# Counting semaphores in the fused cross-attention and linear-pair stage

### Which function is being tuned?

```python
# layer 2, cross attention over 64 context rows of each sequence, weights rounded to a grid
qp, kp, vp = xn @ quantise(Wq) + bq, ctx @ quantise(Wk) + bk, ctx @ quantise(Wv) + bv
x = x + softmax(qp @ kp.T / sqrt(256)) @ vp
# layer 3, a linear pair, one pair of weights for each of 8 groups (here: sequences) of 512 rows
h1 = xn @ W1[g].T + b1[g]            # 256 -> 1024
x = x + h1 @ W2[g].T + b2[g]         # 1024 -> 256
# layer 4 begins: rms norms, rows rounded to 8 bits, gate weights to -1, 0, 1; then the best 2 of 8
gate_logits = bitlinear(rmsnorm(layernorm(x)), gate_w)
```

### What was edited?

Every semaphore that tells of a job's last read counts up over the whole stage. It is raised by the eviction itself, no longer by a drain behind it, and serves both the readers of the data and TensorE's claim of the bank. A table made at build time gives for each job the semaphore and the count that free its bank; TensorE waits for that count and takes nothing off. Readers wait for a growing count as well. At the end of the stage TensorE sets all these semaphores back. The eight bank semaphores, the ones for used weights and biases, and the second one for the exponentials are gone. The drains between dependent instructions on one engine stay. Cut to its core:

```diff
-        free = [sem(f"free{i}") for i in range(BANKS)]
+        av_added, back_added = sem("av_added"), sem("back_added")
+        read_by = {"c0": pre_out, ..., "rows": rows_out, "scores": less_top, "pT": pT_out, "w2T": w2T_out,
+                   "f_rows": f_out, "av": av_added, "gates": logits_made, "outT": outT_out, "pair": pair_out,
+                   "counts": places_made, "back": back_added, "wT": wT_out, "gate_rows": r_out}
+        total, freed, last_in = {done: 0 for done in read_by.values()}, {}, {}
+        for job in early + in_order:
+            done, bank = (read_by[job], early_bank[job]) if isinstance(job, str) else (read_by[job[0]], bank_of[job])
+            total[done] += 1
+            freed[job] = last_in.get(bank)
+            last_in[bank] = (done, total[done])
...
 # SyncE: the weights of sequence g
                     if g >= 2:
-                        sp.wait_ge(w_used, 1)
-                        sp.sem_inc(w_used, -1)
+                        sp.wait_ge(pair_out, DC * (g - 1))
...
 # TensorE
-                def take(bank):
-                    pe.wait_ge(free[bank], 1)
-                    pe.sem_inc(free[bank], -1)
+                def take(job):
+                    if freed[job] is not None:
+                        pe.wait_ge(*freed[job])
...
                 def turn_weights(b):
-                    pe.wait_ge(exp_pe, 1)
-                    pe.sem_inc(exp_pe, -1)
-                    take(bank)
+                    pe.wait_ge(exp_made, b + 1)
+                    take(("pT", b))
...
                 def values(b, i):
                     if i == 0:
-                        pe.wait_ge(pT_out, 1)
-                        pe.sem_inc(pT_out, -1)
-                    take(bank)
+                        pe.wait_ge(pT_out, b + 1)
+                    take(("av", b, i))
...
-                for bank in range(BANKS):
-                    take(bank)
+                for done, n in list(total.items()) + [(rows_made, B), (f_made, B), (exp_made, B), (r_made, B)]:
+                    pe.wait_ge(done, n)
+                    pe.sem_inc(done, -n)
...
 # ScalarE: rows_turned_out, f_rows_out, weights_out, wT_turned, outputs_out, gate_rows_out and early_out likewise
                 def w2_out(g, i):
                     act.wait_ge(w2T_full, 1)
                     act.sem_inc(w2T_full, -1)
                     nc.scalar.activation(w2T[:, 2 * i:2 * i + 2, :].rearrange("p c h -> p (c h)"), ps[:, bank, :],
-                                         ACT.Copy).then_inc(free[bank], 1)
-                    act.drain().then_inc(w2T_out, 1)
+                                         ACT.Copy).then_inc(w2T_out, 1)
...
                 def pair_turned(g, m):
                     nc.scalar.activation(bias[:, g % 2, m:m + 1], ps[:, bank, D:D + 1], ACT.Identity,
-                                         bias=b2_col[:, g * DC + m:g * DC + m + 1]).then_inc(free[bank], 1)
-                    act.drain().then_inc(pair_out, 1)
-                    if m:
-                        act.sem_inc(w_used, 1)
-                        act.sem_inc(b1_used, 1)
+                                         bias=b2_col[:, g * DC + m:g * DC + m + 1]).then_inc(pair_out, 1)
...
 # normalise, f_normalise and experts_rows: the last of four raises the semaphore
-                    act.drain().then_inc(rows_made, 1)
+                    last.then_inc(rows_made, 1)
...
                 def powers(b):
-                    act.wait_ge(less_top, 1)
-                    act.sem_inc(less_top, -1)
+                    act.wait_ge(less_top, b + 1)
-                    act.drain().then_inc(exp_pe, 1)
-                    act.drain().then_inc(exp_dve, 1)
+                    act.drain().then_inc(exp_made, 1)
...
                 def quantise(b):
                     nc.scalar.activation(g_r[:].rearrange("p t d -> p (t d)"), a.rearrange("p t d -> p (t d)"), ACT.Identity,
-                                         bias=minus_up[:])
-                    act.drain().then_inc(r_made, 1)
-                    act.drain().then_inc(a_used, 1)
+                                         bias=minus_up[:]).then_inc(r_made, 1)
...
 # VectorE: less_maximum, f_statistics and the values' additions lose the drain that told of them
-                                            ALU.subtract).then_inc(free[bank], 1)
-                    dve.drain().then_inc(less_top, 1)
+                                            ALU.subtract).then_inc(less_top, 1)
```

More of the change, by code:

```diff
@@ L1266, in middle @@
         r_made, r_turned, r_out, gates_full = (semg(n) for n in ("r_made", "r_turned", "r_out", "gates_full"))
-        a_used = semg("a_used")
+        gw_read, gwT_made, logits_made, places_made = (semg(n) for n in ("gw_read", "gwT_made", "logits_made", "places_made"))
         loaded, b_loaded = lasting("loaded"), lasting("b_loaded")
-        w_loaded, w_used, b1_used = [sem("w_loaded0"), sem("w_loaded1")], sem("w_used"), sem("b1_used")
+        w_loaded = [sem("w_loaded0"), sem("w_loaded1")]
         over = AcrossMax(core, ctx, "c_over", 3, 6, 7)
-        free = [sem(f"free{i}") for i in range(BANKS)]
+        av_added, back_added = sem("av_added"), sem("back_added")
         w_round, v_made = sem("w_round"), sem("v_made")
@@ L1276, in middle @@
         normed, rows_made, rows_turned, rows_out = (sem(n) for n in ("normed", "rows_made", "rows_turned", "rows_out"))
-        sc_full, less_top, exp_pe, exp_dve = (sem(n) for n in ("sc_full", "less_top", "exp_pe", "exp_dve"))
+        sc_full, less_top, exp_made = (sem(n) for n in ("sc_full", "less_top", "exp_made"))
         pT_full, pT_out, av_full = sem("pT_full"), sem("pT_out"), sem("av_full")
@@ L1316, in middle @@
         bank_of = {job: n % BANKS for n, job in enumerate(in_order)}
+        read_by = {"c0": pre_out, "c1": pre_out, "cols": cols_out, "gw": gw_read, "wq": pre_out, "k0": pre_out, "k1": pre_out,
+                   "wk0": pre_out, "wk1": pre_out, "bk": pre_out, "gwT": gwT_made, "scores0": less_top,
+                   **{f"v{i}": v_made for i in range(B // 2)}, **{f"rows{b}{c}": rows_out for b in range(2) for c in range(DC)},
+                   "rows": rows_out, "scores": less_top, "pT": pT_out, "w2T": w2T_out, "f_rows": f_out, "av": av_added,
+                   "gates": logits_made, "outT": outT_out, "pair": pair_out, "counts": places_made, "back": back_added,
+                   "wT": wT_out, "gate_rows": r_out}
+        total, freed, last_in = {done: 0 for done in read_by.values()}, {}, {}
[4 more added lines that the diff above has]
+            last_in[bank] = (done, total[done])
         with nc.Block() as block:
@@ L1380, in turn_rows, with rows @@
                     last.then_inc(done, 1)
-                def rows(b, c, bank):
+                def rows(b, c, job):
+                    bank = early_bank[job] if b < 2 else bank_of[job]
                     if c == 0:
-                        pe.wait_ge(rows_made, 1)
-                        pe.sem_inc(rows_made, -1)
-                    take(bank)
+                        pe.wait_ge(rows_made, b + 1)
+                    take(job)
                     turn_rows(lambda t: xn[:, t, c * P:(c + 1) * P], bank, rows_turned)
@@ L1392, in f_rows, with scores @@
                     if c == 0:
-                        pe.wait_ge(f_made, 1)
-                        pe.sem_inc(f_made, -1)
+                        pe.wait_ge(f_made, b + 1)
                     bank = bank_of["f_rows", b, c]
-                    take(bank)
+                    take(("f_rows", b, c))
                     turn_rows(lambda t: f_xn[:, t, c * P:(c + 1) * P], bank, f_turned)
-                def scores(b, bank):
-                    pe.wait_ge(rows_out, DC)
-                    pe.sem_inc(rows_out, -DC)
-                    take(bank)
+                def scores(b, job):
+                    bank = early_bank[job] if b == 0 else bank_of[job]
+                    pe.wait_ge(rows_out, DC * (b + 1))
+                    take(job)
                     for t in range(TT):
@@ L1436, in turn_w2 @@
                         pe.sem_inc(w_loaded[g % 2], -32)
-                    take(bank)
+                    take(("w2T", g, i))
                     for j in range(2):
@@ L1448, in pair @@
                     if m == 0:
-                        pe.wait_ge(w2T_out, 4)
-                        pe.sem_inc(w2T_out, -4)
+                        pe.wait_ge(w2T_out, 4 * (g + 1))
                         pe.wait_ge(b1_set, 1)
                         pe.sem_inc(b1_set, -1)
-                    take(bank)
+                    take(("pair", g, m))
                     for c in range(FC):
@@ L1460, in turn_pair @@
                     bank = bank_of["wT", g]
-                    pe.wait_ge(pair_out, 2)
-                    pe.sem_inc(pair_out, -2)
-                    take(bank)
+                    pe.wait_ge(pair_out, DC * (g + 1))
+                    take(("wT", g))
                     for c in range(DC):
@@ L1472, in outputs @@
```

(116 more changed lines are left out.)

37 lines of the change are left out of this document (10 added, 27 removed).

### What did one profiled run look like?

One profiled execution on the slowest core, in us unless ns is written; L12 is line 12 of the kernel. 1 busy time (PEld: TensorE's weight loads), 2 busy tenths in 40 slices (PEclk: granted clock), 3 DMA queues, 4 the chain that ended last, 5 costly groups with the idle time before them and its releaser, 6 DMA issues. The chain is left out here.

```text
span 2059.0 us, 40496 instructions
## 1 busy us (share of the span) xinstructions
PE 1648.9 (80%) x13396; PEld 1068.9 (52%) x13396; DVE 1485.0 (72%) x3082; ACT 1251.1 (61%) x2330; POOL 886.8 (43%) x863
## 2 busy tenths in 40 slices
PE   3889999999999999999579988313464698896777
PEld 1456656565666656566357766213232366664333
DVE  6877777788778778878544657686683677776865
ACT  2767767677676767767233667636586444444745
POOL 0656656666665666667300000018342455652000
PEclk9999999999999999999867988755676799997899
DMA  6223232323232322323121212046102412221001
GB/s 206 58 55 71 62 66 58 70 59 70 58 67 59 65 63 58 70 58 71 32 85 58 94 54 83 32 141 213 56 31 62 111 34 41 31 31 21 1 17 67
DMA packets 171126, 135.70 MB, mean 66 GB/s; under 512 B 82259, under 2 KB 153782, under 8 KB 170678
## 3 DMA queue, kind: packets, MB, share of 16 engines
q1 hardware_dynamic: 165558, 118.59, 22.5%
q0 software_dynamic: 5376, 14.69, 3.6%
HBM read 61.92 MB, written 12.58 MB: 36 GB/s over the span
## 5 line engine op out<-in xcount | busy, mean ns | idle before, releaser
L708 DVE TENSOR_REDUCE a_top<-ps 128x2 f32<-128x1024 f32 x256 | 313.2, 1223 | 164.6 <-DVEq L707 164.6
L916 POOL TENSOR_TENSOR a_ops<-a_ident_down,a_top 64x256 f16<-64x256 f32 x256 | 264.8, 1034 | 344.1 <-DVE a_top L708 333.4
L598 ACT ACTIVATE a_p_hi<-ps 128x512 f16<-128x512 f32 x512 | 311.9, 609 | 98.6 <-ACTq L596 98.4
L599 ACT ACTIVATE a_probs<-ps 128x512 f32<-128x512 f32 x512 | 316.6, 618 | 0.0
L927 POOL TENSOR_TENSOR a_p_lo<-a_probs,a_p_hi 128x1024 f16<-128x1024 f32 x128 | 276.0, 2157 | 29.2 <-ACT a_probs L599 11.0
L494 PE MATMUL ps<-a_v_hi,a_p_hi 128*128 128x65 f16 x2048 | 199.9, 195 | 3.2 <-PEq L487 3.2
L497 PE MATMUL ps<-a_v_lo,a_p_hi 128*128 128x64 f16 x2048 | 200.0, 193 | 0.0
L498 PE MATMUL ps<-a_v_hi,a_p_lo 128*128 128x65 f16 x2048 | 199.9, 194 | 0.0
L494 PEld LDWEIGHTS ps<-a_v_hi,a_p_hi 128*128 128x128 f16 x2048 | 188.1, 98 | 18.0 <-issue 4.1
L474 PE MATMUL ps<-a_ops 128*128 128x512 f16 x512 | 194.7, 380 | 3.1 <-ACT a_probs L599 1.8
L497 PEld LDWEIGHTS ps<-a_v_lo,a_p_hi 128*128 128x128 f16 x2048 | 187.2, 99 | 14.3 <-issue 0.3
(11 more groups left out here) (515 smaller groups left out, 3754.8 us busy)
## 6 DMA issues: line engine op xcount, KB each, us to landing
a_ops<-a_qk SPq DMA_DIRECT2D x384, 128.0 KB, 2.4
f_w<-in_L_ffn_W_dram SPq DMA_DIRECT2D x16, 1024.0 KB, 7.6
a_qd<-a_qk SPq DMA_DIRECT2D x128, 64.0 KB, 2.2
g_stage<-in_L_attn_gp_w_dram SPq DMA_DIRECT2D x8, 1024.0 KB, 6.1
X<-in_x_dram SPq DMA_DIRECT2D x8, 512.0 KB, 9.8
expert_rows<-gate_u SPq DMA_DIRECT2D x8, 512.0 KB, 3.3
g_stage<-in_L_attn_dp_w_dram SPq DMA_DIRECT2D x8, 512.0 KB, 7.3
expert_out<-e_c_out SPq DMA_DIRECT2D x8, 512.0 KB, 2.9
```

What stands on the lines that cost most here:

```text
L598: nc.scalar.activation(p_hi[:, h % 2, k, :], scores, ACT.Exp, bias=PROBS_UP, scale=score_scale)
L599: nc.scalar.activation(probs[:, h % 2, k, :], scores, ACT.Exp, bias=PROBS_UP, scale=score_scale).then_inc(powers_made, 1)
L708: nc.vector.tensor_reduce(top[:, c % 2, 2 * pair:2 * pair + 2], ps[:, ROW:ROW + 2, :], AX.X, ALU.max).then_inc(row_taken, 1)
L916: made = nc.gpsimd.tensor_tensor(ops[other, c % 2, i, B_Q, part * HALF:(part + 1) * HALF].rearrange("p (j q) -> p j q", q=HD), ident_down[ ...
```

### What were the times without the change?

| | |
|---|---|
| median of 3 runs | 2071.5 us (2063.62 to 2077.64) |
| profiled execution, its own time | 2060.68 us |
| its span | 2059.0 us |
| mean granted TensorE clock | 0.895 |
| busy: PE, PEld | 1648.9 us (80%), 1068.9 us (52%) |
| busy: DVE, ACT, POOL | 1485.0 us (72%), 1251.1 us (61%), 886.8 us (43%) |
| instructions: PE, DVE, ACT | 13396, 3082, 2330 |

### Did it help?

The edit saved 0.78% of the run time.

The changed kernel takes 2049.78 us, the median of 13 executions (2037.13 to 2053.25); 13 of the kernel before have a median of 2064.07. The ratio is 0.9922 with an interval of 0.9904 to 0.9939: faster by 0.8%, some 16 us by the ratio and 14.3 us by the medians.

What follows compares the result with a forecast made beforehand. It took ScalarE and TensorE to set the end of the fused stage's steady passes in turn. Gains of 14 us (five passes), 6 (elsewhere) and 4 (clock) made 2071.5 - 24, about 2047 us, between 2030 and 2063 in 8 of 10 cases.

Steps and rivals of the forecast that it cites:

- a drain costs ScalarE about 0.3 us: ScalarE's queue in a steady pass: some twenty drains removed, each about 0.3 us, some ten of them in ScalarE's own stretch.
- the softmax weights come about 3 us sooner in a pass: Steady passes of the fused stage: with some ten drains fewer in ScalarE's own stretch, softmax weights about 3 us sooner.
- TensorE's wait for the pair shrinks by 0.8 us: Steady passes: first wait shrinks by 0.8 us, those of 0.61 and 1.48 go; 2.9 us a pass, five passes, 14 us.
- some 6 us from the prologue, the early passes and the tail: Outside the five steady passes: earlier passes, prologue and tail, where each handover loses a drain, give some 6 us more.
- a higher clock, worth some 4 us: TensorE's clock, 0.83 before: fewer pauses may raise it, worth some 4 us more as an estimate.
- VectorE does not take over: In the fused stage VectorE, busy 17.94 of 30 us, does not come to set the end.
- The rival, a TensorE that is granted less: TensorE's clock 0.70 in place of 0.83: five passes lose 24 us, about 2081 us; slower by over 1% given 0.03.
- The likeliest case named, faster by over 1%: Kernel time: faster by over 1% given 0.56, within 1% 0.41, slower by over 1% 0.03.

### Why was the prediction right on the cause and too high on the gain?

The main cause of the measured outcome, a ratio of 0.9922, is the drains that ScalarE lost in the stretch where TensorE stands for it. With all of ScalarE's lost drains put back and the counting semaphores kept, the kernel took 2066.31 us, ratio 0.9992; with all put back but eight a pass at evictions outside that stretch, 2065.39 us, 0.9999. With no drain put back, but one more semaphore instruction at each of TensorE's claims and counted waits, it stayed at 2049.49 us, 0.9920. So the counting semaphores matter because one increment of the eviction can serve both readers, and the drain can go; their cheaper claims do not show in the time, nor do VectorE's drains, which stayed out in all these runs.

- Forecast: a drain costs ScalarE about 0.3 us, read from evictions 0.79 us apart with a drain and 0.48 without. Right: they now start 0.48 us apart, and with the drains alone put back the stretch of eight took 10.89 us in place of 8.66, 0.28 each. Before the change it took 11.40, and 11.12 in the pass ahead, so up to 0.5 us of what it won came from something else that the change took away; which part is not separated. The page "ScalarE: Activation LUTs" of the Trainium skill, section "Step-by-step: what each stage is for", says that the engine's stages are pipelined and give one element per cycle and lane, 0.833 ns, once full. By that figure 512 columns behind one another are estimated at 427 ns; the trace's 0.48 us lies 0.05 above it. With a drain between, the trace has the next eviction start 0.19 us behind the end of the one before, which takes 0.60.
- Forecast: the softmax weights come about 3 us sooner in a pass. Nearly right: 2.74 us from the pair's second half on.
- Forecast: TensorE's wait for the pair shrinks by 0.8 us and its waits for the normalised rows and for the softmax weights go, 2.9 us in each of five passes, 14 us. This step failed in size, in two ways. The wait for the pair fell from 1.96 to 0.98 us and that for the softmax weights from 1.48 to 0.17, but that for the normalised rows only from 0.61 to 0.51. The clock hides part of it there: from the turned pair to those rows TensorE took 2.92 us in place of 4.28, as the transposes of the weights between ran at full clock; in a pass at full clock in both traces this wait fell from 2.07 to 0.97. In all, a pass at equal clock won 2.0 us (25.90 to 23.90, both at 1.00) or, at 0.82 to 0.83 and against the kernel with the drains put back, 1.5 and 1.8 us. And four passes won it, not five: the last took 31.89 us against 32.10, as TensorE stood there for VectorE's choice of the experts, 7.55 us against 3.34. That makes 6 to 8 us in place of 14.
- Forecast: some 6 us from the prologue, the early passes and the tail. Too much: the traces show some 4 us of shorter waits. Each of the first two passes has 1.1 us less of a wait for the normalised rows. From the stage's first matmul to the turning of the first softmax weights it took 42.6 and 43.0 us in two traces of the changed kernel, against 44.2 before. That did not last to the first turned pair (66.6 and 67.6 us, against 66.9), as TensorE had full clock for some 3 us of it before (1.00 from 1078 to 1080 us) and stayed at 0.50 in these two traces (1074 to 1086 us). From the last turned pair to the last count it took 52.3 us against 52.6.
- Forecast: a higher clock, worth some 4 us; no row stood behind that size. The direction held in the traces: the six passes ahead of the last together took 170.5 us before and 151.9 and 161.7 in two traces of the changed kernel. The waits above add up to 10 to 12 us, so of the 14 to 16 gained 2 to 6 are left for the clock, as an estimate. Executions at like mean clock say the same: of those measured side by side, five of the kernel before and four of the changed one had a mean clock of 0.894 or 0.895, with medians of 2059.78 and 2048.86 us, 10.9 apart. Whether the change raises the clock is not settled. A pass at 0.82 takes nearly 5 us more than at 1.00, and the same kernel showed four full passes of these six in one execution and two in another.
- Forecast: VectorE does not take over. Right in a steady pass, where it is busy 18.37 of 24.30 us; wrong in the last one, as said.
- The rival, a TensorE that is granted less, did not come: no trace of the changed kernel shows a steady pass below 0.82.

The sum was 24 us and the gain is 14 to 16. The predicted 2047 us lies close to the measured 2049.78 partly by luck: the three executions known then had a median of 2071.5 us, and thirteen have 2064.07. The likeliest case named, faster by over 1%, did not come; 0.8% falls in the 0.41 given to within 1%.

What stays open is whether the clock falls because of the pauses. With the drains, it fell from 1.00 to 0.50 in a pass behind pauses of 1.61 and 1.42 us and came back about 10 us later. Filling those two pauses with extra transposes moved the standing to the next wait, 1.36 us, and the clock fell as before. In the changed kernel, filling left four passes of four at 1.00 and a median of 2042.73 us, but one execution without filling showed the same four passes, and the two kernels were not measured side by side. The page "TensorE: Matmul & The Clock Gate" of the Trainium skill, section "A second HAM failure mode: psum-queue depth-cycling", tells of a kernel whose short and frequent idle times between groups of matmuls made the clock swing between its two levels. These traces show the swing within a pass, 1.00 to 0.50 and back; that the pauses make it is not shown here.

### What carries over to other kernels?

A drain that only tells a reader of the data costs its engine the overlap with the next instruction, here 0.3 us at 512 columns; when estimating the gain, count only those that stand ahead of something the bounding engine waits for (of some twenty a pass, eight that did not were worth nothing). Ask of every pass whether another engine sets its end: in the last pass of this stage VectorE did, and it won 0.2 us. Where one eviction must tell two parties, a count that grows over the stage lets one increment serve both. When two traces differ by a pass, compare passes at the same granted clock first: here an apparent 6.6 us a pass (30.9 to 24.3) held only some 2 us of shorter waits.

### What did the runs show of the hardware?

TensorE's granted clock changes within a pass, and not in the same passes of every execution: the same instructions took 24.08 us at a mean of 1.00 in one execution of the changed kernel and 28.96 us at 0.82 in another. A drain between two ScalarE evictions of 512 columns had the second start 0.79 us behind the first, in place of 0.48. Two more semaphore instructions of TensorE ahead of the pair lengthened the wait for it from 0.99 to 1.23 us; with one at each claim and counted wait a full pass grew by 0.18 us only.
